# Fewer unconverted chunks and smaller, more numerous buffer halves in a mask-and-multiply kernel

## What was changed

Only the weights with the left rows, and 4 chunks, come unconverted, each in a load and with a semaphore of its own. GpSimd's loads and VectorE's preparation of the weights wait for the weights' load alone; the first mask waits for the 4 chunks. The 72 other main chunks come in six converted loads of 12 (each half three times) in place of four of 16. The mask loop over the 8 further plain chunks falls away. The tail is as it was.

```diff
-PLAIN_LOADS = [4, 8]
-PLAIN = sum(PLAIN_LOADS)
-HALF = 16
-TURNS = 2
+PLAIN = 4
+HALF = 12
+TURNS = 3
...
-        x_plain = sb("x_plain", [P, X_AT + PLAIN * BATCH], I32)
+        x_plain = sb("x_plain", [P, max(X_AT + PLAIN * BATCH, TAIL * TRUNK // 2)], I32)
...
-            a, end = W_AT, X_AT
-            for n, k in enumerate(PLAIN_LOADS):
-                end += k * BATCH
-                sp.dma_start(x_plain[:, a:end], x[:, a:end]).then_inc(plain_loaded[n], 16)
-                a = end
+            end = X_AT + PLAIN * BATCH
+            sp.dma_start(x_plain[:, W_AT:X_AT], x[:, W_AT:X_AT]).then_inc(weights_loaded, 16)
+            sp.dma_start(x_plain[:, X_AT:end], x[:, X_AT:end]).then_inc(plain_loaded, 16)
...
-                pool.wait_ge(plain_loaded[0], 16)
+                pool.wait_ge(weights_loaded, 16)
                 for b in range(2 * TURNS):
...
-
-                dve.wait_ge(plain_loaded[0], 16)
+                dve.wait_ge(weights_loaded, 16)
...
+                dve.wait_ge(plain_loaded, 16)
                 make_mask(masks_all[:, :], x_plain[:, LEFT_AT:X_AT + QUAD * BATCH]).then_inc(mask_ready, RING)
-                for k in range(RING, PLAIN_PAIRS, RING):
-                    a = X_AT + k * PAIR * BATCH
-                    dve.wait_ge(plain_loaded[1], 16)
-                    dve.wait_ge(mask_used, k)
-                    make_mask(masks_all[:, LEFT:LEFT + QUAD * BATCH],
-                              x_plain[:, a:a + QUAD * BATCH]).then_inc(mask_ready, RING)
```

More of the change, by code:

```diff
@@ L66, in build @@
     assert x.shape[1] == X_AT + CHUNKS * BATCH
-    assert MAIN == PLAIN + 2 * TURNS * HALF and all(k % QUAD == 0 for k in PLAIN_LOADS + [HALF])
+    assert MAIN == PLAIN + 2 * TURNS * HALF and PLAIN == QUAD and HALF % QUAD == 0
     assert PAIRS % RING == TRUNK_PAIRS % RING == 0
@@ L97, in build @@
         acc = ctx.enter_context(nc.psum_tensor("acc", [P, TILES, 512], F32))
-        plain_loaded = [sem(f"plain_loaded{n}") for n in range(len(PLAIN_LOADS))]
+        weights_loaded = sem("weights_loaded")
+        plain_loaded = sem("plain_loaded")
         half_loaded = [sem(f"half_loaded{h}") for h in range(2)]
```

## What the kernel has to compute

```python
m = (x0 > 0).astype(W.dtype)
s = m @ W
q = m @ jnp.sum(W * W, axis=-1)
return 0.5 * (jnp.sum(s * s, axis=-1) - q)
```

## Baseline

| | us |
|---|---|
| time, median of 3 runs (lowest, highest) | 127.55 (127.4, 127.59) |
| the profiled execution's own time | 127.51 |
| its span in the trace | 126.2 |
| VectorE busy | 49.2 (39%) |
| TensorE matmuls busy | 39.4 (31%) |
| GpSimd busy | 8.9 (7%) |
| DMA's share of the chain that ended last | 84% |

### Profiler output for the unedited kernel

How to read it: one execution, slowest core, us unless ns; L and a number is a source line. 1 busy time by engine, 2 the same in 40 slices (tenths; PEclk the granted TensorE clock), 3 DMA queues, 4 the chain that set the end, 5 groups by cost and what they waited for, 6 DMA issues and landing times.

```text
span 126.2 us, 2054 instructions
## 1 busy us (share of the span) xinstructions
PE 39.4 (31%) x812; PEld 35.2 (28%) x812; DVE 49.2 (39%) x60; POOL 8.9 (7%) x18
## 2 busy tenths in 40 slices
PE   0000000150045971000783000684000594447553
PEld 0000000040044861000773000574000483446441
DVE  0005999800646670001680000762000665423553
POOL 0005400000000001000008800000000000000000
PEclk9999999999999998555555555555555559555555
DMA  4999995998977997997797799799779998999990
GB/s 131 425 491 436 395 332 166 332 291 208 332 166 166 280 218 166 197 301 166 166 332 166 166 301 197 166 208 291 166 166 239 218 218 185 218 215 208 208 198 5
DMA packets 2304, 29.78 MB, mean 236 GB/s; under 512 B 512, under 2 KB 896, under 8 KB 1280
## 3 DMA queue, kind: packets, MB, share of 16 engines
q0 software_dynamic: 1872, 22.28, 83.3%
q1 hardware_dynamic: 432, 7.50, 14.3%
HBM read 52.06 MB, written 0.00 MB: 413 GB/s over the span
## 4 chain that ended last, share of the span: by engine, by line
DMA 84%; DVE 5%; PE 5%; POOL 2%; issue 2%; another core or an unknown queue 1%; DVEq 0%
DMA x_plain<-x_dram 47%; DMA x_half<-x_dram 38%; PE acc L266 5%; DVE masks_all L186 3%; POOL x_half L148 1%; DVE mask_last L186 1%; POOL x_plain L154 1%; DVE sums L236 1%; DVE sums L246 0%; DVE halves L259 0%; DVEq L186 0%; DVEq L204 0%; DVEq L223 0%; DVEq L130 0%
## 5 line engine op out<-in xcount | busy, mean ns | idle before, releaser
L266 PE MATMUL acc<-wq_parts,masks_all 128*128 (+2 forms) x791 | 37.9, 219 | 83.3 <-DVE masks_all L186 83.0
L266 PEld LDWEIGHTS acc<-wq_parts,masks_all 128*128 128x128 bf16 (+2 forms) x791 | 34.2, 118 | 86.9 <-issue 86.7
L186 DVE TENSOR_SCALAR masks_all<-x_half 128x2048 bf16 x32 | 21.9, 694 | 44.3 <-DMA x_half<-x_dram 37.1
L186 DVE TENSOR_SCALAR masks_all<-x_plain 128x1792 bf16<-128x1792 bf16 (+4 forms) x11 | 13.3, 1217 | 17.6 <-DMA x_plain<-x_dram 12.9
L148 POOL DMA_DIRECT2D x_half<-x_dram x4 | 2.3, 566 | 62.8 <-DVE masks_all L186 52.3
L171 DVE SCALAR_TENSOR_TENSOR w_sq<-x_plain 128x1584 f32<-128x1584 f32 x1 | 1.8, 1808 | 10.7 <-DMA x_plain<-x_dram 10.7
L154 POOL DMA_DIRECT2D x_plain<-x_dram x5 | 2.7, 556 | 0.0
L160 POOL DMA_DIRECT2D x_last<-x_dram x4 | 2.2, 592 | 0.0
L183 DVE TENSOR_TENSOR wq_parts<-wq_rest,wq_parts 128x1683 bf16<-128x1683 f32 x1 | 1.9, 1917 | 0.0
L179 DVE TENSOR_TENSOR wq_rest<-wq,wq_parts 128x1683 f32<-128x1683 f32 x1 | 1.9, 1911 | 0.0
L266 PE MATMUL acc<-wq_parts,mask_last 128*128 128x51 bf16 x21 | 1.5, 222 | 1.5 <-DVE mask_last L186 1.3
(11 more groups left out here) (5 smaller groups left out, 0.5 us busy)
## 6 DMA issues: line engine op xcount, KB each, us to landing
x_half<-x_dram POOLq DMA_DIRECT2D x4, 4096.0 KB, 31.2
x_plain<-x_dram SPq DMA_DIRECT2D x1, 4096.0 KB, 31.3
x_plain<-x_dram SPq DMA_DIRECT2D x1, 3224.0 KB, 10.0
x_plain<-x_dram POOLq DMA_DIRECT2D x1, 1792.0 KB, 39.1
x_plain<-x_dram POOLq DMA_DIRECT2D x1, 1344.0 KB, 45.0
x_plain<-x_dram POOLq DMA_DIRECT2D x1, 896.0 KB, 48.8
x_plain<-x_dram POOLq DMA_DIRECT2D x1, 448.0 KB, 50.4
x_last<-x_dram POOLq DMA_DIRECT2D x1, 320.0 KB, 52.0
```

What stands on the lines that cost most here:

```text
L186: return nc.vector.tensor_scalar(dst, src, 0.0, None, ALU.is_gt)
L266: return nc.tensor.matmul(acc[:, j, 0:PARTS * COLS], mask, weights, start=start, stop=stop, skip_group_check=True)
```

## A guess before measuring

The prediction took the kernel to be bound by reading x from HBM, bytes unchanged at 52.06 MB. 127.55 us less 0.3 us for shorter queue overlap, tail unchanged, gave about 127.3 us, range 126.5 to 128.0 us.

## On the chip

About level: a run takes 0.15% more time than it did.

| | before | after |
|---|---|---|
| time, median (lowest, highest), 22 runs each, us | 127.53 (127.37, 127.77) | 127.67 (127.58, 127.87) |
| ratio, 95% interval | 1 | 1.0015 [1.0009, 1.0020] |
| profiled execution, us | 127.51 | 127.70 |
| its span, us | 126.2 | 126.2 |
| span, mean, us (28 runs of the kernel before made beside the experiments; the 22 runs after) | 126.16 | 126.17 |

The change costs 0.14 us by the medians. It is 0.15% by the ratio, and the interval leaves out a ratio of 1. The loss does not lie in what the trace records: the spans are the same, and what the measured time holds besides the span has grown by 0.22 us; the lowest value after (1.47 us) lies above the highest before (1.36 us).

What follows compares the result with a forecast made beforehand.

Steps and rivals of the forecast that it cites:

- reading bounds the kernel: Whole kernel: reading x from HBM is the limit, with DMA engines busy from the second slice to the last but one.
- the change leaves the bytes alone: HBM reads: the 52.06 MB stay; only requests move and eight chunks (4.19 MB) become converted ones.
- the overlap of the plain and the converted queue costs something: Start, before 59.4 us: 1.2 of 2.6 us lost is skew and both queues in flight; shortening the overlap gains 0.3 us.
- nothing changes outside the trace: Time outside the recorded span: the prediction did not mention it and gave it no term in its sum.
- two more loads add boundaries: Main loads: strongest way to a slower end; with faster plain reads half a microsecond together, 128.0 us; chance of slower 0.22.
- nothing new starves: Load queue: first half of 12 lands near 24 us; next request goes out some 8.9 us before the queue is empty.

## Looking back

### Why the prediction was right in its mechanism and wrong in its direction

The prediction gave 127.3 us, 0.2 us faster; the change made the kernel 0.14 us slower, 127.53 to 127.67 us. The miss has two parts: a gain of 0.3 us inside the trace that did not come, and a loss outside it that the sum had at nothing.

*That reading bounds the kernel, and that the change leaves the bytes alone: right, and the main cause of the measured outcome.* In both kernels the DMA engines read 52.06 MB, at 433 GB/s while the main chunks stream, so an earlier start brings nothing: from the first to the last recorded instruction both take 126.2 us. All 76 main chunks have landed at 98.21 us before and at 98.18 us after. VectorE starts 4.7 us earlier and then waits 9.4 us for each half. With all six halves left as int32, so that 46.56 MB were written in place of 27.69, the kernel took 127.66 us: what is written does not matter, and what is read does. The Trainium skill, page "DMA: Bandwidth & Descriptors", section "Anatomy of one DMA — SWDGE (gpsimd) path", puts a transfer at 2.0 us and its bytes over 436 GB/s; the rate agrees with the 433.6 GB/s of the kernel after. The section "Where 436 GB/s comes from" of the same page says that for HBM to SBUF a limit of some 358 GB/s binds, an HBM stack's 716 GB/s over two cores; here, with one core running, the measurement is higher and decides.

*That the overlap of the plain and the converted queue costs something, of which 0.3 us would come back: wrong, and the step that failed.* The prediction found 2.6 us lost at the start, put 1.4 us down to the first transfer's latency, and read the other 1.2 us as skew and mixing. Nothing came back: the mean span is 126.16 us before and 126.17 us after. The greater part of the 1.2 us is latency too, that of the landing. The weights' load of 1.20 MB needs 2.78 us at the rate and landed 5.28 us after its issue, so 2.5 us go by besides its bytes before any converted load was requested. In the run in which GpSimd waited for the 4 plain chunks, nothing was moved from 10 to 12 us, and the wait for these chunks ended at 10.89 us: at least 0.9 us lie between the last byte and its signal. And the loss is the same in both kernels: 41.05 MB (weights, left rows and 76 chunks) take 94.7 us at the rate, and they landed 97.5 us after the first issue before and 97.4 us after, 2.8 us lost each time. With the early start alone put into the kernel before (the weights in a load of their own, and GpSimd waiting for this load only), both queues had work for 36 us in place of 21.5 us, and the same 24.28 MB had landed at 59.47 us in place of 59.45 us. The same omission made the first half land at 25.6 us where 24 us were forecast.

*That nothing changes outside the trace: a term that the prediction had at nothing without saying so, and it made the loss.* The time less the span was 1.30 us before (1.25 to 1.36 in 28 runs) and is 1.52 us after (1.47 to 1.57 in 22 runs). These 0.22 us are the whole of the measured loss, and more than its 0.14 us: the 28 runs were made beside the experiments, where the kernel before took 127.45 us in place of 127.53 us. They are there too with six halves unconverted (1.52 us), with 24 main loads in place of six (1.52 us) and with GpSimd waiting for the 4 plain chunks (1.53 us, one run), and they are not there in the kernel before with the early start alone (1.28 us) or with eight main loads (1.30 us). So none of these is the cause; what in the rest of the change makes them stays open.

*That two more loads add boundaries: right as a cost, but taken as the unlikely side, mis-sized, and not what made the loss.* The prediction put half a microsecond on more loads and faster plain reads together. Plain reads are not faster (127.66 us with all halves unconverted against 127.67 us). A queued load costs some 0.05 us: with each of the six cut in four, 18 more cost 0.87 us, and with the four loads of the kernel before cut in two, the time rose by a factor of 1.0012 [1.0003, 1.0021]. In both cases the span grew by it, to 127.03 and 126.31 us. Two more loads would come to 0.10 us, but the span of the changed kernel does not show them; something makes up for them, and it was not found. Whether the 0.05 us belongs to the load or to its 144 packets was not separated either.

*That nothing new starves: right.* The request for the third half goes out 9.1 us before the half in flight lands (8.9 us were forecast). It holds because the two parts of the change came together. This early start alone took 129.21 us: the 8-chunk plain load then shared the engines with two converted loads, landed at 42.4 us in place of 32.5 us, held up the first half's masks, and the next request came so late that the third half landed 1.85 us later than it would have. The smaller sizes alone, with GpSimd waiting for the 4 plain chunks, took 131.13 us (one run): the engines stood idle from 10 to 12 us. Each part opens a gap that the other closes; together they give back the span of the kernel before.

### What to carry to other kernels

When the transfer engines are full from the first bytes to the last, an earlier start of the compute only lengthens its waits; count the bytes read, not those written, and ask at one late point in the stream whether the same bytes are there sooner. Take the fixed part of a transfer from a lone one, issue to landing, before reading a gap between rate and time as contention. Price the number of queued loads by cutting them further; the cost is small. And before putting a loss of a few tenths of a microsecond down to anything in the trace, compare the spans: where they are the same, as here, the loss lies outside them, however well a cost inside fits its size.

### What the runs showed of the hardware that was not expected

Loads that convert int32 to bf16 in flight read at 433.6 GB/s, and the same loads unconverted at 432.9 (6.29 MB in 14.53 us): the rate follows the bytes read.

A plain load of 4.19 MB that was queued early landed 10 us later when converted loads came beside it 4.8 us sooner (42.4 against 32.5 us), although the sum of both queues kept its rate. Between two queues an early issue is no promise of an early landing.

Starting a dry queue again is dear: in the run in which GpSimd waited for the 4 plain chunks, 18.2 us passed between their landing (10.9 us) and the first half's (29.1 us), of which reading at the full rate is 14.5 us.

The mean granted clock of TensorE was 1.0 in the profile with unconverted halves and 0.724 in the profile after (full speed in part of the span, half in the rest), and the two kernels took 127.66 and 127.67 us: with TensorE waiting for masks, and these for bytes, its clock does not show.

The time outside the recorded span is not the same for every program: it was 1.24 to 1.36 us in all 43 runs of the kernel before and the two made from it, and 1.47 to 1.57 us in all 37 runs of the kernel after and the three made from it.
